# A 3x3 convolution's tile rows in five chunks (4, 5, 5, 5, 5) in place of six of 4

### What is the reference?

```python
# --- layer 0 (conv_preact) ---
x = x + _L0_conv_ref(_gn(x), L0_conv_Wq, ..., L0_conv_bv)
# --- layer 1 (conv_preact) ---
x = x + _L1_conv_ref(_gn(x), L1_conv_weight_matrix)
return x

def _L1_conv_ref(x, weight_matrix):      # weight_matrix: (256*3*3, 256)
    w = weight_matrix.reshape(c_in, kh, kw, c_out).transpose(3, 0, 1, 2)
    return jax.lax.conv_general_dilated(x, w, window_strides=(1, 1), padding=[(1, 1), (1, 1)],
                                        dimension_numbers=('NCHW', 'OIHW', 'NCHW'))
```

### What was edited?

Five chunks of 4, 5, 5, 5 and 5 tile rows take the place of six of 4. The buffers of a chunk are sized for 5 tile rows, and the first chunk uses 4 of them. Each helper takes the chunk as well as the position, and cuts its views to the chunk's tile rows. VectorE's chunk 1 is written out ahead of the loop, as chunk 0 was. The cut to the core:

```diff
-CR = 16
-TR = CR // WT
-CCH = H // CR
-CW = CR * W
-XR = CR + 2
+TRS = (4, 5, 5, 5, 5)
+TR = max(TRS)
+CCH = len(TRS)
+CW = TR * WT * W
+FIRST_GAP = (TR - TRS[0]) * WT * W
+XR = TR * WT + 2
...
+        def tile_rows(c):
+            return TRS[c] if isinstance(c, int) else TR
+
+        def pixels(c):
+            if isinstance(c, int):
+                return slice(WT * W * sum(TRS[:c]), WT * W * sum(TRS[:c + 1]))
+            return bass.ds(c * CW - FIRST_GAP, CW)
...
-        def product(p, m):
-            return psum[:, (HALVES * p + m) % 6, 0:TR * W].rearrange("p (t w) -> p t w", w=W)
+        def product(c, p, m):
+            return psum[:, (HALVES * p + m) % 6, 0:tile_rows(c) * W].rearrange("p (t w) -> p t w", w=W)
...
-            with sp.Fori(0, CCH) as i:
+            def store(i, first):
                 sp.wait_ge(s_y, YS * i + YS)
-                sp.dma_start(out.rearrange("(a p) n -> p a n", p=P)[:, :, bass.ds(i * CW, CW)],
-                             value[:, :, bass.ds(i * CW, CW)]).then_inc(s_stored, 16)
+                sp.dma_start(out.rearrange("(a p) n -> p a n", p=P)[:, :, pixels(i)],
+                             value[:, :, pixels(i)]).then_inc(s_stored, 16)
+
+            peeled(sp, CCH, store)
...
-                                last = pe.matmul(product(p, m).rearrange("p t w -> p (t w)"),
+                                last = pe.matmul(product(i, p, m).rearrange("p t w -> p (t w)"),
                                                  u_w[:, n, p, wl, m * P:(m + 1) * P],
-                                                 v_ring[:, p % VS, vl, :, n // 3, n % 3:n % 3 + W],
+                                                 v_ring[:, p % VS, vl, 0:tile_rows(i), n // 3, n % 3:n % 3 + W],
                                                  start=n == 0 and j == 0, stop=n == NK - 1 and j == 2)
...
             conv_steps(0, first=True)
-            with dve.Fori(1, CCH - 1) as i:
+            conv_steps(1)
+            with dve.Fori(2, CCH - 1) as i:
                 conv_steps(i)
```

More of the change, by code:

```diff
@@ L309, in member, with transformed, split_part, term @@
             return bass.ds((i + TRIPLES * j) * RC, RC)
[L311 to L315, removed]
-        def product(p, m):
-            return psum[:, (HALVES * p + m) % 6, 0:TR * W].rearrange("p (t w) -> p t w", w=W)
+        def tile_rows(c):
[4 more added lines that the diff above has]
+            return bass.ds(c * CW - FIRST_GAP, CW)
+        def transformed(c, p):
+            return v_buf[:, p % 2, 0:tile_rows(c)].rearrange("p t (k w) -> p (t k) w", w=W)
+        def split_part(c, p, part):
+            return v_ring[:, p % VS, part, 0:tile_rows(c), :, 1:W + 1].rearrange("p t k w -> p (t k) w")
+        def product(c, p, m):
+            return psum[:, (HALVES * p + m) % 6, 0:tile_rows(c) * W].rearrange("p (t w) -> p t w", w=W)
+        def term(buffer, c, m):
+            return buffer[:, m, 0:tile_rows(c)]
         @block.sync
@@ L560, in rows, with next_rows @@
                 for k in halves:
-                    src = value[:, k, bass.ds(c * CW + (lo - 1) * W, n * W)]
+                    if isinstance(c, int):
+                        src = value[:, k, pixels(c).start + (lo - 1) * W:pixels(c).start + (lo - 1 + n) * W]
+                    else:
+                        src = value[:, k, bass.ds(c * CW - FIRST_GAP + (lo - 1) * W, n * W)]
                     act.activation(xc[:, lo:lo + n, k, :], src.rearrange("p (h w) -> p h w", w=W), ACT.Identity,
                                    bias=nbias[:, 1, k:k + 1], scale=rstd[:, 1, k:k + 1]).then_inc(s_xc, 1)
-            def next_rows(c, last=False):
+            def next_rows(c, before, last=False):
+                end = WT * tile_rows(before)
                 act.wait_ge(s_vt, POS * c)
-                act.activation(xc[:, 0:2], xc[:, CR:XR], ACT.Copy).then_inc(s_halo, 1)
+                act.activation(xc[:, 0:2], xc[:, end:end + 2], ACT.Copy).then_inc(s_halo, 1)
                 act.wait_ge(s_halo, c + 1)
@@ L570, in next_rows @@
                     act.activation(xc[:, XR - 1], zeros[:, :, :], ACT.Copy).then_inc(s_halo, 1)
-                rows(c, 2, CR - 1 if last else CR)
+                rows(c, 2, CW // W - 1 if last else CW // W)
             def hi(c, p, first=False):
@@ L577, in hi @@
                     act.wait_ge(s_m, 2 * q - 2 * VS + 2)
-                act.activation(split_part(p, 0), transformed(p), ACT.Copy).then_inc(s_hi, 1)
+                act.activation(split_part(c, p, 0), transformed(c, p), ACT.Copy).then_inc(s_hi, 1)
             def copy_product(i, p, first):
@@ L584, in copy_product @@
                         act.wait_ge(s_y, YS * i + (8 if p == 3 else 0))
-                    act.activation(odd_b[:, m], product(p, m), ACT.Copy).then_inc(s_e, 1)
+                    act.activation(term(odd_b, i, m), product(i, p, m), ACT.Copy).then_inc(s_e, 1)
             def conv_copies(i, first=False, before_last=False, last=False):
@@ L595, in conv_copies @@
                     if p == 2 and not last:
-                        next_rows(i + 1, before_last)
+                        next_rows(i + 1, i, before_last)
             act.activation(xc[:, 0], zeros[:, :, :], ACT.Copy).then_inc(s_halo, 1)
-            rows(0, 1, XR - 1, (0,))
+            rows(0, 1, WT * TRS[0] + 1, (0,))
             hi(0, 0, True)
@@ L1014, in transform @@
             def transform(c, p):
-                d = [xc[:, j:j + WT * (TR - 1) + 1:WT].rearrange("p t k w -> p t (k w)") for j in range(6)]
-                v, t1, t2 = v_buf[:, p % 2], t_buf[:, 0], t_buf[:, 1]
+                tr = tile_rows(c)
+                d = [xc[:, j:j + WT * (tr - 1) + 1:WT].rearrange("p t k w -> p t (k w)") for j in range(6)]
+                v, t1, t2 = v_buf[:, p % 2, 0:tr], t_buf[:, 0, 0:tr], t_buf[:, 1, 0:tr]
                 steps = (2, 2, 4, 4, 5, 6)[p]
@@ L1047, in split, with add @@
                 dve.wait_ge(s_hi, POS * c + p + 1)
-                dve.tensor_tensor(split_part(p, 1), transformed(p), split_part(p, 0).bitcast(F32), ALU.subtract
+                dve.tensor_tensor(split_part(c, p, 1), transformed(c, p), split_part(c, p, 0).bitcast(F32), ALU.subtract
                                   ).then_inc(s_lo, 1)
             def out_rows(i, m, j, n=1):
-                v = value[:, m, bass.ds(i * CW, CW)].rearrange("p (t j w) -> p j t w", j=WT, w=W)
+                v = value[:, m, pixels(i)].rearrange("p (t j w) -> p j t w", j=WT, w=W)
                 return v[:, j:j + 2 * n - 1:2]
-            def add(i, m, j, term, factor):
+            def add(i, m, j, part, factor):
                 dst = out_rows(i, m, j).rearrange("p j t w -> p (j t) w")
-                dve.scalar_tensor_tensor(dst, term, factor, dst, ALU.mult, ALU.add).then_inc(s_y, 1)
+                dve.scalar_tensor_tensor(dst, part, factor, dst, ALU.mult, ALU.add).then_inc(s_y, 1)
             def take(i, p, first=False):
@@ L1065, in take @@
                             dve.wait_ge(s_y, YS * i + (0 if p == 1 else 8))
-                        dve.tensor_tensor(sum_b[:, m], product(p - 1, m), odd_b[:, m], ALU.add
+                        dve.tensor_tensor(term(sum_b, i, m), product(i, p - 1, m), term(odd_b, i, m), ALU.add
                                           ).then_inc(s_sd, 1)
@@ L1069, in take @@
                         dve.wait_ge(s_sd, base + m + 1)
-                        dve.tensor_tensor(odd_b[:, m], product(p - 1, m), odd_b[:, m], ALU.subtract
+                        dve.tensor_tensor(term(odd_b, i, m), product(i, p - 1, m), term(odd_b, i, m), ALU.subtract
                                           ).then_inc(s_sd, 1)
@@ L1074, in take @@
                         dve.wait_ge(s_sd, base + m + 3)
-                        for j, term in ((0, sum_b), (1, odd_b)):
+                        for j, pair in ((0, sum_b), (1, odd_b)):
                             for jj in (j, j + 2):
-                                add(i, m, jj, term[:, m], -1.0 / 6.0)
+                                add(i, m, jj, term(pair, i, m), -1.0 / 6.0)
                 elif p == 3:
@@ L1080, in take @@
                         dve.wait_ge(s_sd, base + m + 3)
[L1081 to L1084, removed]
+                        add(i, m, 0, term(sum_b, i, m), 1.0 / 24.0)
+                        add(i, m, 2, term(sum_b, i, m), 4.0 / 24.0)
+                        add(i, m, 1, term(odd_b, i, m), 2.0 / 24.0)
+                        add(i, m, 3, term(odd_b, i, m), 8.0 / 24.0)
                 elif p in (4, 5):
@@ L1088, in take @@
                         dve.wait_ge(s_y, YS * i + 16)
-                        add(i, m, 0 if p == 4 else 3, product(p, m), 0.25 if p == 4 else 1.0)
+                        add(i, m, 0 if p == 4 else 3, product(i, p, m), 0.25 if p == 4 else 1.0)
             def conv_steps(i, first=False, last=False):
@@ L1105, in conv_steps @@
                         split(i + 1, p + 2 - POS)
-            src = value[:, 1, 0:(XR - 1) * W]
```

(4 more changed lines are left out.)

### Where does the old version spend its time?

How to read it: one execution, slowest core, us unless ns; L and a number is a source line. 1 busy time by engine, 2 the same in 40 slices (tenths; PEclk the granted TensorE clock), 3 DMA queues, 4 the chain that set the end, 5 groups by cost and what they waited for, 6 DMA issues and landing times.

```text
span 548.1 us, 7376 instructions
## 1 busy us (share of the span) xinstructions
PE 444.1 (81%) x2198; PEld 370.0 (68%) x2198; DVE 442.3 (81%) x724; ACT 237.2 (43%) x326; POOL 104.7 (19%) x132
## 2 busy tenths in 40 slices
PE   0154887999897777868951699999999999999995
PEld 0112334555576556646741699999999999999995
DVE  4798969999389999999987878678688589589561
ACT  0083758998586555646632142141141151231110
POOL 1180000000129566657453000000000000000000
PEclk9995997999999879788985699999999999999998
DMA  9950000101524345244421000200200200201102
GB/s 288 406 240 1 0 0 2 29 29 29 151 66 121 93 106 134 79 108 115 129 87 43 1 1 1 116 0 2 115 0 0 115 0 0 115 0 73 42 0 115
DMA packets 14821, 40.41 MB, mean 74 GB/s; under 512 B 1747, under 2 KB 8534, under 8 KB 14678
## 3 DMA queue, kind: packets, MB, share of 16 engines
q1 hardware_dynamic: 12118, 33.15, 17.4%
q0 software_dynamic: 2688, 7.08, 5.0%
HBM read 30.79 MB, written 9.44 MB: 73 GB/s over the span
## 4 chain that ended last, share of the span: by engine, by line
PE 53%; DVE 21%; issue 12%; ACT 6%; DMA 3%; POOL 2%; DVEq 1%; SPq 0%; ACTq 0%; POOLq 0%
PE psum L757 43%; PE psum L645 4%; DVE column_max L945 3%; DMA xn<-x 3%; PE psum L700 3%; DVE scratch L901 2%; DVE class_max L931 2%; DVE scratch L851 2%; DVE value L956 2%; DVE scratch L857 2%; DVE ext L828 1%; POOL xn L380 1%; DVE stats L961 1%; ACT xn L442 1%; ACT scratch L505 1%
## 5 line engine op out<-in xcount | busy, mean ns | idle before, releaser
L757 PE MATMUL psum<-v_ring,u_w 128*128 128x384 f32 x1296 | 235.5, 344 | 9.0 <-DVE v_ring L1048 9.0
L757 PEld LDWEIGHTS psum<-v_ring,u_w 128*128 128x128 f32 x1296 | 235.2, 190 | 9.1 <-issue 9.1
L700 PE MATMUL psum<-wq_sb,scratch 128*128 128x256 f32 x288 | 82.7, 420 | 9.9 <-DVE class_max L931 7.3
L578 ACT ACTIVATE v_ring<-v_buf 128x768 fp32r<-128x768 f32 x36 | 30.5, 846 | 107.0 <-PE psum L757 101.1
L700 PEld LDWEIGHTS psum<-wq_sb,scratch 128*128 128x128 f32 x288 | 54.6, 210 | 28.2 <-DVE class_max L931 10.5
L645 PE MATMUL psum<-xn,scratch 128*128 (+1 forms) x120 | 57.6, 617 | 1.8 <-ACT value L469 1.8
L388 POOL TENSOR_TENSOR value<-value,scratch 128x384 f32 (+1 forms) x48 | 48.1, 1020 | 53.1 <-DVE value L956 52.1
L1048 DVE TENSOR_TENSOR v_ring<-v_buf,v_ring 128x768 fp32r<-128x768 f32 x36 | 34.3, 953 | 23.2 <-ACT v_ring L578 23.2
L828 DVE TENSOR_REDUCE ext<-xn x24 | 40.1, 1741 | 0.3 <-issue 0.3
L585 ACT ACTIVATE odd_b<-psum 128x384 f32<-128x384 f32 x24 | 11.8, 492 | 61.2 <-PE psum L757 61.2
L645 PEld LDWEIGHTS psum<-xn,scratch 128*128 128x128 f32 x120 | 21.9, 195 | 23.3 <-issue 23.2
(11 more groups left out here) (102 smaller groups left out, 633.0 us busy)
## 6 DMA issues: line engine op xcount, KB each, us to landing
xn<-x SPq DMA_DIRECT2D x12, 768.0 KB, 16.1
scratch<-x SPq DMA_DIRECT2D x48, 192.0 KB, 2.5
out<-value SPq DMA_DIRECT2D x6, 1536.0 KB, 5.2
table_ring<-inverse POOLq DMA_DIRECT2D x24, 288.0 KB, 3.2
region_w<-wconv SPq DMA_DIRECT2D x6, 384.0 KB, 3.2
region_w<-forward SPq DMA_DIRECT2D x1, 1728.0 KB, 19.7
scratch<-wvT SPq DMA_DIRECT2D x1, 256.0 KB, 15.4
wq_sb<-wqT SPq DMA_DIRECT2D x1, 256.0 KB, 19.9
```

Source lines behind the costliest of these rows:

```text
L578: act.activation(split_part(p, 0), transformed(p), ACT.Copy).then_inc(s_hi, 1)
L700: pe.matmul(query_ps[:, d], fq[:, j, a, d * P:(d + 1) * P], wq_sb[:, a, :], start=a == 0, stop=False)
L757: last = pe.matmul(product(p, m).rearrange("p t w -> p (t w)"), u_w[:, n, p, wl, m * P:(m + 1) * P], v_ring[:, p % VS, vl, :, n // 3, n % ...
```

### How long did it take before?

| | us |
|---|---|
| time before, median of 3 runs | 549.52 (549.24 to 550.45) |
| span of the profiled execution | 548.1 |
| TensorE matmul busy in the span | 444.1 |
| VectorE busy in the span | 442.3 |
| ScalarE busy in the span | 237.2 |
| matmuls of the convolution, busy | 235.5, 1296 of them |

### Faster or slower?

Change in run time: +0.24%.

The changed kernel takes 551.61 us (median of 20 runs, 550.59 to 552.99) against 550.41 us before (20 runs, 549.24 to 552.36): a ratio of 1.0024, 95% interval 1.0014 to 1.0034. It is slower by about 1.2 us.

A forecast was written before the change was run, and what follows sets the result against it. The prediction took TensorE to bound the kernel where the change acts: 549.5 - 4.2 (fewer matmuls) + 1.0 (longer tail), about 546 us, put at 545 because a larger gain seemed likelier than none; range 529 to 551.

The forecast's parts named there:

- TensorE bounds the stretch, and VectorE stays hidden: From 306.3 us on, TensorE multiplies without a pause; VectorE is busy about three quarters of that time and stays hidden.
- If each carries the same 20 ns: Convolution matmuls at full clock: 864 of 480 columns take 219.6 ns each, all matmuls 228.5 instead of 232.8 us.
- the forecast gain of 4.2 us: Convolution matmuls: saving from 1296 to 1080 matmuls over the same columns, at about 20 ns per matmul not streaming.
- The prediction's other way to faster: Convolution matmuls: weight load (190 ns) sets 179.6 ns; 480 columns hide it at 200 ns, 21 us less, 530 us.
- The strongest way to slower: Convolution matmuls: moving operand read at 2.14 columns per ns, 480 take 224.5 ns; longer tail gives 550.6 us; slower 0.12.
- The half clock: 17 weight loads take 5.3 us, some 0.32 us each: 384 columns at 1.2 GHz, little left over.
- The tail: Last add and store, exposed after the last matmul, grow: 0.14 us of 0.56 and about 0.9 of 5.2, 1.0 us.

### Why was the prediction wrong?

The main cause of the outcome: at full clock a float32r matmul of this convolution costs 0.468 ns per column and little or nothing per matmul. 384 columns took 179.6 ns and 480 took 224.6; the line through both meets zero columns at -0.4 ns. The changed kernel's own first chunk, still of 384 columns, ran at 180.3 ns, which would leave 3 ns per matmul; the prediction counted on 20. So taking 1296 matmuls to 1080 over the same columns changed nothing (the convolution ran 235.54 us before and 235.53 after), and what is left of the change is its last chunk: the last store went from 1536 to 1920 KB and landed after 6.1 us in place of 5.2, and the last addition took 0.1 us more, both after the last matmul. That 1.0 us is the measured 1.2 us within its interval (0.8 to 1.9 us). With the last store cut back to 1536 KB alone, the kernel took 550.72 us against 551.06 for the kernel before beside it, 0.9993 times as long (0.9978 to 1.0008).

- TensorE bounds the stretch, and VectorE stays hidden: right. TensorE waited once, 9.0 us before its first product, before and after.
- The step that failed: "If each carries the same 20 ns", the cost per matmul that fewer matmuls were to save. One size had been measured, 179.6 ns for 384 columns, 19.6 ns above a column per clock at 2.4 GHz. The prediction put the excess on each matmul, which made 219.6 ns for 480; it measured 224.6. The excess is carried by the columns: 19.6 ns at 384 and 24.6 at 480 are the same 0.051 ns per column. So 864 matmuls took 5.0 ns more each, 4.3 us in all, and ate the forecast gain of 4.2 us.
- The prediction's other way to faster, a weight load that sets the 179.6 ns and hides behind 480 columns, was not there. 480 columns took 224.6 ns, not 200, and with each matmul cut to 192 columns the distance was 111.7 ns, so a new set of weights can be had much oftener than every 179.6 ns. The 190 ns in the weight loads' records are a length, not the distance that one load must keep from the next.
- "The strongest way to slower", a moving operand read at 2.14 columns per ns and a longer tail, is what happened as far as the pace per column goes; that the moving operand sets it was not shown. Its 550.6 us on a base of 549.5 are 1.1 us more; measured were 1.2 on a base of 550.4. It was given a chance of 0.12 for slower, too little: the profile before held nothing that spoke against it.
- The half clock had been read rightly as far as it went: there the matmuls of 384 columns start 0.32 us apart, a column per clock at 1.2 GHz, so the excess belongs to the full clock. That decided between none of the readings. A limit on how fast columns are delivered fits it, and so does a limit on loads. It doesn't rule out a cost per matmul either: with bfloat16 read in one unbroken run, 384 columns took 320 ns at the half clock, and at full clock 384 and 480 columns each took 2.5 ns more than a column per clock.
- The tail came out as forecast: 1.0 us forecast, 7.32 - 6.31 = 1.01 us measured. In part that was luck. The forecast let the store grow "by a quarter" and wrote about 0.9 us of 5.2, where a quarter is 1.3, and no row before gave the 0.9; it measured 0.9. The last addition was put at 0.14 us more and took 0.1.

Where the excess per column comes from was told apart by changing what TensorE reads. For 480 columns: 224.6 ns with float32r in rows of 96; 225.3 with all taps at the same offset; 217.4 with float32r in one unbroken run; 206.4 with bfloat16 in rows; 202.5 with bfloat16 unbroken. So the element type makes 15 to 18 ns of the 24.6 and the breaks between rows 4 to 7. Both grow with the columns, which is why longer matmuls don't thin them out: in the first chunks of the same runs, with 384 columns, the type made 13 to 15 ns (for one, 180.3 against 165.6 in rows) and the breaks 3 to 5 (180.3 against 175.1 in float32r). The bfloat16 runs changed weights and moving data at once; which of the two sets the pace per column was not tried alone.

The Trainium skill, "TensorE: Matmul & The Clock Gate", section "Back-to-back issue gap", gives N / 2.4 + 2.5 ns between isolated matmuls at full clock. Unbroken bfloat16 agrees (202.5 ns for 480 columns, 162.5 for 384), although here each matmul had a weight load of its own; float32r in rows does not (224.6), and there the measurement decides.

### What carries over to other kernels?

From one size nobody can tell a cost per instruction from a cost per column: divide the excess both ways, and price both, before a gain is counted on fewer, larger instructions. Cutting the work the other way shows the difference only until another limit is met; here 192 columns ran at 111.7 ns, off the line of 384 and 480. And when work is regrouped into larger pieces, look at the last piece: its addition and its store are exposed, and here their 1.0 us was all of the change's effect that the runs resolve.

### What did the runs show of the hardware that was not expected?

- At full granted clock a float32r stream in rows of 96 runs at 0.468 ns per column and an unbroken one at 0.453, a bfloat16 stream at 0.430 in rows and 0.422 unbroken (480 columns each); only the last is near a column per clock at 2.4 GHz. The last is also the only one with the same excess at both sizes, 2.5 ns at 384 and at 480 columns.
- Cutting 384 float32r columns into twice 192 made the convolution's matmuls longer by a quarter (111.7 x 2 = 223.4 ns in place of 179.6) and the kernel 55 us longer, while 480 in place of 384 gave nothing: a longer matmul stops helping somewhere between 192 and 384 columns. At the half clock the matmuls of 192 columns came every 213 ns, so the floor that they met is about twice as long there.
- A float32r weight load is on record with a mean of 190 to 193 ns whether matmuls follow each other every 111.7, 179.6 or 224.6 ns.
